# Moving SBUF homes by 32, 64 and 192 bytes, and keeping two more output tiles for the end of layer 1's attention

## What was changed

Homes: `bvs` (4 bytes per partition) goes from behind `wo` to in front of `xT`. Unused tiles of 64 bytes (`gap0`) and 192 bytes (`gap1`) are put around `kv` in layer 0's attention and around `wv_hi`, `wv_lo` in layer 1's. Small tiles (`gb`, `gs`, `us`, `part`, `terms`, `rinv`, and the FFN1 statistics) go behind the large ones, or, where 64 bytes in all are wanted in front of a large one, are given that size or put there. No engine's instructions change by it, only addresses. Output tiles: in the last step of the last pair TensorE makes two tiles instead of three; four are made in the epilogue, three of them before the transposes of the next FFN's first tile, in the banks bv, by, bt and bo0; and the order of the tiles of A and B is changed.

```diff
         g = {
             "res": k.sb("res", [P, NT, HID]),
+            "bvs": k.sb("bvs", [P, 1]),
             "xT": (k.sb("xT_hi", [P, KC, T], F32R), k.sb("xT_lo", [P, KC, T], F32R)),
...
     qb = k.sb("qb", [P, T], F32R)
+    cs = k.sb("cs", [P, NT, P], F32R)
+    k.sb("gap0", [P, 16])
     kv = (k.sb("kv_hi", [P, T], F32R), k.sb("kv_lo", [P, T], F32R))
-    cs = k.sb("cs", [P, NT, P], F32R)
+    k.sb("gap1", [P, 48])
...
-        part = t.sb("part", [P, NI * 3 * HID // NH], I32)
...
-        gb = t.sb("gb", [P, 1])
-        terms = t.sb("terms", [P, P])
         q = [(t.sb(f"q{i}_hi", [P, HALF], F32R), t.sb(f"q{i}_lo", [P, HALF], F32R)) for i in range(2)]
         o = [(t.sb(f"o{i}_hi", [P, HALF], F32R), t.sb(f"o{i}_mix", [P, HALF], F32R)) for i in range(2)]
 
+        gb = t.sb("gb", [P, 16])[:, 0:1]
         pr = [t.sb(f"pr{i}", [P, 2, S]) for i in range(NB)]
...
+        part = t.sb("part", [P, NI * 3 * HID // NH], I32)
+        terms = t.sb("terms", [P, P])
...
-        self.ws = {n: (k.sb(f"w{n}_hi", [P, self.PIECE], F32R), k.sb(f"w{n}_lo", [P, self.PIECE], F32R))
-                   for n in ("o", "v")}
+        self.ws = {"o": (k.sb("wo_hi", [P, self.PIECE], F32R), k.sb("wo_lo", [P, self.PIECE], F32R))}
+        k.sb("gap0", [P, 16])
+        self.ws["v"] = (k.sb("wv_hi", [P, self.PIECE], F32R), k.sb("wv_lo", [P, self.PIECE], F32R))
+        k.sb("gap1", [P, 48])
...
         pr = [k.sb(f"pr{i}", [P, 3 * P]) for i in range(2)]
+        rinv = [k.sb(f"rinv{i}", [P, 2]) for i in range(2)]
         pt_all = k.sb("pt", [P, 2, 3 * P], F32R)
...
         last_tiles = ((A, 0), (A, 1), (A, 2), (A, 3), (A, 4), (B, 0), (B, 1), (A, 5), (B, 2), (B, 3),
-                      (A, 6), (B, 4), (B, 5), (A, 7), (B, 6), (B, 7))
-        last_banks = (bv, by, bx) * 4 + (bv, by, bv, by)
-        last_bank_user = {**{i: i - 3 for i in range(3, 13)}, 13: 10, 14: 12, 15: 13}
-        last_steps = {(0, 3): (0, 1), (1, 0): (2, 3), (1, 1): (4, 5, 6), (1, 2): (7, 8, 9), (1, 3): (10, 11, 12)}
+                      (B, 4), (B, 5), (A, 6), (A, 7), (B, 6), (B, 7))
+        last_banks = (bv, by, bx) * 4 + (bv, by, bt, bo[0])
+        last_bank_user = {i: i - 3 for i in range(3, 14)}
+        last_steps = {(0, 3): (0, 1), (1, 0): (2, 3), (1, 1): (4, 5, 6), (1, 2): (7, 8, 9), (1, 3): (10, 11)}
...
                 def epilogue():
                     out_sum(NSTEP - 1, 3)
                     outs(NSTEP - 1, 1, 3)
+                    end.begin(dve, 0, 0)
+                    add_last(12)
+                    add_last(13)
                     end.xlo(dve, 0, 0)
-                    for i in range(13, 16):
-                        add_last(i)
+                    add_last(14)
+                    add_last(15)
...
                 def epilogue():
-                    pe.wait_ge(s_oadd, before_last + 12)
+                    for i in (12, 13, 14):
+                        out_last(i)
                     end.turn(pe, 0, 0)
-                    out_last(13)
+                    out_last(15)
                     end.first(pe)
-                    out_last(14)
-                    out_last(15)
                     end.tensor(pe)
```

More of the change, by code:

```diff
@@ L136, in build @@
             "wo": k.sb("wo", [P, HID]),
-            "bvs": k.sb("bvs", [P, 1]),
             "mag": k.sb("mag", [P, NH]),
@@ L185, in tail_weights @@
             "gms": list(zip(each("gm_hi", [P, 2, P], F32R), each("gm_lo", [P, 2, P], F32R))),
-            "gb": each("gb", [P, 1]),
             "wvs": each("wv_both", [P, 2, VH], F32R),
-            "os": k.sb("os", [P, T]), "magT": k.sb("magT", [1, P])}
+            "os": k.sb("os", [P, T]), "gb": each("gb", [P, 1]), "magT": k.sb("magT", [1, P])}
 def fetch_head(sp, io, first, h):
@@ L941, in __init__ @@
         self.ws = (k.sb("w_hi", [P, 3, HID], F32R), k.sb("w_lo", [P, 3, HID], F32R))
-        self.gs, self.us, self.ds = k.sb("gs", [P, NI]), k.sb("us", [P, NI]), k.sb("ds", [P, HID])
         self.sg, self.h = k.sb("sg", [P, HALF]), k.sb("h", [P, HALF])
         self.hs = (k.sb("h_hi", [P, HALF], F32R), k.sb("h_lo", [P, HALF], F32R))
+        self.ds = k.sb("ds", [P, HID])
+        self.gs, self.us = (k.sb(n, [P, 32])[:, 0:NI] for n in ("gs", "us"))
         self.k = k
@@ L1225, in __init__ @@
         self.b11, self.b21 = first[:, 0, :, :], first[:, 1, :, :]
-        self.ws = {n: (k.sb(f"w{n}_hi", [P, self.PIECE], F32R), k.sb(f"w{n}_lo", [P, self.PIECE], F32R))
-                   for n in ("o", "v")}
+        self.ws = {"o": (k.sb("wo_hi", [P, self.PIECE], F32R), k.sb("wo_lo", [P, self.PIECE], F32R))}
+        k.sb("gap0", [P, 16])
+        self.ws["v"] = (k.sb("wv_hi", [P, self.PIECE], F32R), k.sb("wv_lo", [P, self.PIECE], F32R))
+        k.sb("gap1", [P, 48])
         n = self.BLOCK
-        self.words = 6 * self.PIECE + 8 * 2 * HALF + 14 * n + 8 * n
+        self.words = 64 + 6 * self.PIECE + 8 * 2 * HALF + 14 * n + 8 * n
         ffn1_weights(ffn_raw, k)
@@ L1340, in run @@
         rsum = [k.sb(f"rsum{i}", [P, 2]) for i in range(2)]
-        rinv = [k.sb(f"rinv{i}", [P, 2]) for i in range(2)]
         bx, by, bv = (k.ps(n) for n in ("bx", "by", "bv"))
@@ L1644, in add_last @@
                 def add_last(i):
+                    if i >= 14:
+                        dve.wait_ge(s_oadd, before_last + i - 1)
                     add_out(before_last + i, last_tiles[i][1], last_banks[i])
@@ L1747, in unit @@
                             for i in last_steps.get((hd, t), ()):
-                                if i == 12:
-                                    end.begin(dve, 0, 0)
                                 add_last(i)
@@ L2012, in __init__ @@
         bm = ffn1_part(raw, KC)[1:]
-        st, mv, rs = k.sb("st2", [P, 6]), k.sb("mv2", [P, 2]), k.sb("rs2", [P, 1])
         x = [k.sb(f"x{i}", [P, HID]) for i in range(2)]
@@ L2018, in __init__ @@
         prod = k.sb("prod", [P, E * DK])
-        sc, nm, nms, ex = k.sb("sc", [P, E]), k.sb("nm", [P, 1]), k.sb("nms", [P, 1]), k.sb("ex", [P, E])
-        sm, ri = k.sb("sm", [P, 1]), k.sb("ri", [P, 1])
-        gate = k.sb("gate", [P, E])
         wh = k.sb("wh", [P, E, R])
@@ L2025, in __init__ @@
         yo = [k.sb(f"yo{i}", [P, HID]) for i in range(2)]
+        st, mv, rs = k.sb("st2", [P, 6]), k.sb("mv2", [P, 2]), k.sb("rs2", [P, 1])
+        sc, nm, nms, ex = k.sb("sc", [P, E]), k.sb("nm", [P, 1]), k.sb("nms", [P, 1]), k.sb("ex", [P, E])
+        sm, ri = k.sb("sm", [P, 1]), k.sb("ri", [P, 1])
+        gate = k.sb("gate", [P, E])
         bx, bw, bq1, bq0, bk0, bk1, br0, br1 = (k.ps(n) for n in (
```

## The computation

```python
x = layernorm(x + L0_attn(x))   # 32 heads, low-rank q and kv, softmax(q k^T / sqrt(192)) v
x = layernorm(x + L0_ffn(x))    # int32 weights with scales, silu(gate) * up, then down; I = 1376
x = layernorm(x + L1_attn(x))   # 32 heads of 128, causal softmax, out = attn @ wo
x = layernorm(x + L1_ffn(x))    # x @ W.T + b, plus 8 gated low-rank adapters (16 ranks each)
```

## Baseline

| | |
|---|---|
| time, median of 3 runs | 1474.76 us (1473.42 to 1476.17) |
| profiled execution: its own time | 1474.53 us |
| its span | 1472.6 us |
| mean granted TensorE clock | 0.995 |
| TensorE matmul (PE) busy | 1423.7 us, 97% |
| TensorE weight load (PEld) busy | 1252.0 us, 85% |
| VectorE (DVE) busy | 1026.6 us, 70% |
| ScalarE (ACT) busy | 890.6 us, 60% |
| GpSimd (POOL) busy | 783.5 us, 53% |

### One profiled run, no edit

One profiled execution on the slowest core, in us unless ns is written; L12 is line 12 of the kernel. 1 busy time (PEld: TensorE's weight loads), 2 busy tenths in 40 slices (PEclk: granted clock), 3 DMA queues, 4 the chain that ended last, 5 costly groups with the idle time before them and its releaser, 6 DMA issues.

```text
span 1472.6 us, 30227 instructions
## 1 busy us (share of the span) xinstructions
PE 1423.7 (97%) x8737; PEld 1252.0 (85%) x8737; DVE 1026.6 (70%) x2516; ACT 890.6 (60%) x2444; POOL 783.5 (53%) x827
## 2 busy tenths in 40 slices
PE   6999999999899989999999999999999999999997
PEld 4899999998577767898898898898889889889786
DVE  3899999998777675656656655656665665665865
ACT  3788888888454536565655555655565555556611
POOL 3455555555321127856657556566576565664521
PEclk9999999999999999999999999999999999999999
DMA  5433333321345401010010110100101111000200
GB/s 177 148 91 94 92 100 91 91 75 49 95 136 157 122 8 58 30 57 28 29 56 28 52 33 28 57 28 28 57 28 42 43 28 57 28 28 29 79 22 36
DMA packets 56104, 92.83 MB, mean 63 GB/s; under 512 B 6016, under 2 KB 27008, under 8 KB 56064
## 3 DMA queue, kind: packets, MB, share of 16 engines
q1 hardware_dynamic: 56064, 92.33, 21.1%
HBM read 81.82 MB, written 2.10 MB: 57 GB/s over the span
## 4 chain that ended last, share of the span: by engine, by line
PE 59%; POOL 2%; DVE 2%; issue 1%; DMA 0%; ACT 0%; POOLq 0%; SPq 0%; DVEq 0%
PE c_bv L101 7%; PE c_bv L102 7%; PE c_bv L103 7%; PE c_bx L101 4%; PE c_bx L103 4%; PE c_bx L102 4%; PE c_by L101 3%; PE c_by L102 3%; PE c_by L103 3%; PE c_bt L1853 3%; PE c_bs L1843 1%; PE c_bs L101 1%; PE c_bo L103 1%; PE c_bo L1863 1%; PE c_bs L103 1%; PE c_bo L101 1%
## 5 line engine op out<-in xcount | busy, mean ns | idle before, releaser
L531 POOL TENSOR_TENSOR h_pr<-h_pr,h_rinv 128x512 f32<-128x512 f32 x128 | 133.2, 1041 | 144.4 <-DVE h_rinv L657 142.1
L1423 POOL TENSOR_TENSOR c_qk<-g_y,c_qk 128x512 fp32r<-128x512 f32 x96 | 124.0, 1292 | 144.7 <-ACT c_qk L1524 144.7
L1284 POOL TENSOR_TENSOR b_sw_lo<-b_slots,b_sw_hi 128x512 fp32r<-128x512 f32 (+1 forms) x128 | 148.5, 1160 | 10.2
L1282 POOL CAST b_sw_hi<-b_slots 128x512 fp32r<-128x512 f32 (+1 forms) x128 | 72.9, 569 | 135.0 <-DMA b_slots<-in_w_qk 134.6
L101 PE MATMUL c_bv<-b_wv_hi,g_xT_hi 128*128 128x256 f32 x504 | 141.0, 280 | 0.0
L102 PE MATMUL c_bv<-b_wv_lo,g_xT_hi 128*128 128x256 f32 x504 | 140.9, 280 | 0.0
L103 PE MATMUL c_bv<-b_wv_hi,g_xT_lo 128*128 128x256 f32 x504 | 140.7, 279 | 0.0
L1524 ACT ACTIVATE c_qk<-g_y 128x512 fp32r<-128x512 f32 x96 | 60.9, 634 | 105.1 <-DVE g_y L1659 74.7
L1624 DVE TENSOR_TENSOR c_bo<-c_bo,g_wo 128x128 f32<-128x128 f32 x128 | 38.3, 299 | 120.7 <-ACT g_wo L1499 119.8
L568 ACT ACTIVATE h_pr<-h_bs,h_nmax 128x256 f32<-128x256 f32 x256 | 119.2, 479 | 2.5 <-DVE h_nmax L652 2.4
L1489 ACT ACTIVATE c_pr<-c_pr,c_rinv 128x128 f32<-128x128 f32 (+1 forms) x256 | 101.8, 448 | 8.2 <-DVE c_rinv L1614 8.2
(11 more groups left out here) (379 smaller groups left out, 5200.1 us busy)
## 6 DMA issues: line engine op xcount, KB each, us to landing
f_wi<-in_w_ffn SPq DMA_DIRECT2D x66, 256.0 KB, 2.7
b_slots<-in_w_qk SPq DMA_DIRECT2D x64, 256.0 KB, 3.0
a_w<-in_w_head SPq DMA_DIRECT2D x28, 352.0 KB, 2.9
h_part<-in_w_ffn SPq DMA_DIRECT2D x32, 264.0 KB, 2.7
h_o_mix<-h_o_hi SPq DMA_DIRECT2D x64, 128.0 KB, 2.2
b_raw_v<-in_w_v SPq DMA_DIRECT2D x16, 512.0 KB, 4.7
b_raw_o<-in_w_o SPq DMA_DIRECT2D x16, 512.0 KB, 4.4
b_ffn_w<-in_w_ffn SPq DMA_DIRECT2D x4, 576.0 KB, 5.6
```

The lines of the kernel that those rows point to most:

```text
L531: pool.tensor_tensor(pr[b][:, :, :], pr[b][:, :, :], rinv[b][:, :][:, :, None].to_broadcast([P, 2, S]), ALU.mult)\
L1282: pool.tensor_copy(self.sw[0][:, a:b], self.slots[:, a:b]).then_inc(self.s_whi, 1)
L1284: pool.tensor_tensor(self.sw[1][:, a:b], self.slots[:, a:b], f32(self.sw[0][:, a:b]), ALU.subtract)\
L1423: pool.tensor_tensor(lo, src, f32(hi), ALU.subtract).then_inc(s_sumlo, 1)
```

## On the chip

The edit hardly moved the run time (-0.36%).

| | before | after |
|---|---|---|
| time, median of 7 runs | 1476.17 us (1473.42 to 1477.87) | 1469.71 us (1469.29 to 1471.8) |
| ratio after / before | | 0.9964, 95% interval 0.9955 to 0.9973 |
| profiled execution: time, span | 1474.53, 1472.6 us | 1469.58, 1467.6 us |
| mean granted TensorE clock in it | 0.995 | 0.992 |

The change made the kernel faster by 0.36%: 5.3 us by the ratio (4.0 to 6.6 by its interval), 6.5 by the two medians, 5.0 by the spans of the two profiled executions.

The account below looks back on a forecast made before the run. Taking TensorE as the bound of nearly every stage, the prediction summed its spacing gains and the end to about 8 us, nearly all on the path: 1467 us, range 1461 to 1473.

Parts of the forecast that it names:

- TensorE bounds nearly every stage: Whole kernel: TensorE busy 97% of the span at granted clock 0.995, so the spacing of matmul starts counts.
- 512 columns are cheapest with congruent homes: Matmuls of 512 columns seem cheapest at distance 0; about 930 on g_xT win 3 ns each, 3 us.
- 256 columns are dearest when congruent: Matmuls of 256 columns seem dearest at distance 0; the change puts most such homes 64 bytes apart.
- the 1536 values: Value matmuls, already at 117 ns, win between nothing and 1 us; in the strongest contrary case they cost 5 us.
- The c_bo matmuls: 512 matmuls of 120 ns each, homes congruent before the change, win 3 ns each, 1.5 us.
- Layer 0's attention: 1280 scores and values of layer 0 win 1 to 2 ns, 2 us; its queries win 0.5 us.
- The end: Three kept tiles fill TensorE's idle 1.38 us before the next FFN's first tile, saving about 1.3 us.

## Looking back

### Why the prediction was right in its cause and too large in its sum

The measured outcome's main cause is the address distance between the stationary and the moving home of a matmul. With the homes moved and the output tiles left alone the kernel took 0.9973 of the time before (0.9963 to 0.9983), with only the tiles changed 0.9995 (0.9986 to 1.0004). With every home shifted by the same 32 bytes it took 0.9994 (0.9984 to 1.0003) at unchanged spacings, so it is how the homes lie to each other and not the address. The FFN's down products are the check on a matmul's own two homes: they went from 233.0 to 232.5 ns when xT alone was moved, and to 227.3 when their own distance became 0.

- That TensorE bounds nearly every stage, and that a nanosecond per matmul is a nanosecond of the kernel, held: it was busy 97% of both spans, and in layer 1's attention (834.60 to 831.85 us) the 2.75 us went with no new wait before the last step. In layer 0's FFN it held in part: TensorE's waits there grew from 8.2 to 8.9 us and took back 0.7 us.
- That 512 columns are cheapest with congruent homes held, and was worth more than the 3 ns forecast: with xT moved into congruence the products on it fell from 232.9 to 227.8 ns in the FFN, and from 233.0 to 229.6 in layer 1. 352 times 5.1 and 576 times 3.4 ns are 3.8 us against the 3 forecast. The FFN's down products, which the forecast left out, also became congruent and fell from 233.0 to 227.3 ns, 176 times, 1.0 us. But it is no rule for every matmul of 512 columns: the 112 products of layer 0's attention into a_acc became congruent too and went from 230.4 to 234.5 ns.
- That 256 columns are dearest when congruent held for the values: with only xT moved, so that the values had distance 0, they went from 116.9 to 119.5 ns and took away all that the 512 columns won (ratio 1.0003).
- The step that failed is the one on the 1536 values, "already at 117 ns, between nothing and 1 us" won. At the new distance they went to 117.9 ns: 1.5 us lost. The forecast took the distance as a size without a sign, on which 64 bytes ought to lie on the good side of 32. It has a direction: with the moving home 64 bytes below the stationary one instead of above, and all else as in the change, the values took 116.2 ns and the kernel 0.9936 of the time before (0.9919 to 0.9952), instead of 0.9964. Those 1.7 ns on 1536 values are 2.6 of the 4 us between the two kernels.
- The c_bo matmuls were forecast to win 3 ns each, 1.5 us. Over the trace, their distances to whatever came next went from 119.0 to 118.7 ns: 512 times 0.3 ns are 0.2 us. Layer 0's attention was forecast at 2.5 us with its queries and gave 1.25: added up with the homes moved alone, its scores won 0.5 us, its values 1.0 and its queries 0.2, and the products into a_acc, which the forecast left out, lost 0.4.
- The end was forecast at 1.3 us. The idle 1.38 us in front of the next FFN's first transposes did vanish, but 1.36 us of idle time came up some eight microseconds ahead of it: the tile of pair A that had stood there was put into the epilogue, and the tile of pair B that took its place needs outputs that VectorE finishes at 1388.63 us. From the last c_bo to the first e_br the saving is 0.46 us; the stage ahead gave up what the kept tile should have saved there. The forecast looked only at the gap that was filled and not at what the filling was taken from.
- The clock was not in the sum. The profiled executions differ by two stretches at 1.2 GHz at the edges of stages, about 2 us, and such stretches came also in the kernel with only the tiles changed. Over 25 executions the kernel before had a mean granted clock of 0.989 to 0.995 (0.9922 on average), the changed one over 7 of 0.989 to 0.993 (0.9917): a scatter between executions, which does not explain the gain.

So the forecast of about 8 us (its terms add up to 8.3 to 9.3) became 5.3 by the ratio: more than forecast from the 512 columns on xT, less from layer 0's attention and c_bo, a term with the wrong sign, and an end that paid a third of its price. The forecast's own terms gave 4.2 us (3.8 - 1.5 + 0.2 + 1.25 + 0.46). That the time came nearer than this is in part luck, as terms that the forecast did not have helped, mainly the down products, the last FFN (0.60 us) and layer 1's output projection (1.0 us with the homes moved alone, though its own homes were congruent before and after).

What the distance does inside the chip is not shown. That the next stationary tile is read while the moving tile of the matmul before streams, and that the two reads meet in the memory, would fit; it is only argued. Nor is the distance of one matmul's own two operands the whole rule. With the moving home 64 bytes below the stationary one the values took 115.1 ns in a kernel in which xT had been moved, and 116.2 in one in which wv had. With wv 32 bytes above xT instead of 64, c_bo, its own homes untouched, fell from 118.7 to 116.6 ns. And the output projection, its own homes untouched, fell from 230.0 to 228.4 ns when only xT and the tiles behind it, up to wo, were moved. Which other home these follow, and whether other engines' accesses have a part in it, stays open.

### What to carry to other kernels

When TensorE is the bound and its matmuls stand back to back, read the distance from start to start for each kind of matmul, and compare kinds of the same width: a difference of 1 to 5 ns between them is something that unused bytes between homes can change, without touching an instruction. Here congruent homes were best for most products of 512 columns, though not for all, and worst for the values of 256, and the sign of the offset mattered; try both, and measure every kind that moves with them. And when work is kept back to fill a wait, look at what then stands in the place it left, since its own inputs may not be there yet.

### What the runs showed of the hardware

- The spacing of back-to-back matmuls depended on the distance between their homes: 227.5 to 233.0 ns at 512 columns (2.4%, layer 0's FFN on xT), 115.1 to 119.5 ns at 256 (3.8%, layer 1's values), at a granted clock of 1.0. The Trainium skill's page "TensorE: Matmul & The Clock Gate", section "Back-to-back issue gap", gives the isolated gap as N / 2.4 + 2.5 ns, by estimate 215.8 and 109.2 ns. No stream of this kernel came down to that; the measurements decide here.
- The Trainium skill's page "SBUF — State Buffer", section "Who interferes with whom", gives TensorE two independent read ports, one for the moving operand and one for the weights, and says that it never waits on anyone. The runs show that the place of its operands in SBUF changes its pace by up to 5.5 ns a matmul, which one would not expect if its reads met nothing; whether its two reads meet each other or another engine's access, no run here shows.
- The same kernel's executions lose different amounts to the clock: the kernel before had a mean granted clock of 0.989 to 0.995 over 25 executions. The half-clock stretch at the first stage's end was absent in the profiled execution of the kernel before and present in those of all eight others, beginning between 32.3 and 37.1 us, behind microseconds in which TensorE waited for part of the time (in the changed kernel it was busy 2.41 of 4 us just ahead). The Trainium skill's page "TensorE: Matmul & The Clock Gate", section "What's actually happening", calls the activity window free-running, not reset when the kernel starts; the scatter seen here agrees.
